# A recurrent layer and a ternary feed-forward layer on 8 cores: the fourth-quarter product of each seven ahead of the next set's first product

**Profile.** How to read it: one execution, slowest core, us unless ns; L and a number is a source line. 1 busy time by engine, 2 the same in 40 slices (tenths; PEclk the granted TensorE clock), 3 DMA queues, 4 the chain that set the end, 5 groups by cost and what they waited for, 6 DMA issues and landing times.

```text
span 1660.3 us, 26670 instructions; the slowest of 8 cores (1655.4 to 1660.3 us)
## 1 busy us (share of the span) xinstructions
PE 1626.4 (98%) x7978; PEld 754.1 (45%) x7978; DVE 941.9 (57%) x1368; ACT 871.8 (53%) x1179; POOL 791.9 (48%) x522
## 2 busy tenths in 40 slices
PE   5899999999999999999999999999999999999998
PEld 2445555544444444444444444444444444444443
DVE  2676666658875474456347445634744563474367
ACT  1356666544355636644653664465366446536633
POOL 2001111110018786856858485675858568563600
PEclk9999999999999999999999999999999999999999
DMA  9568776752446836734763673486367448636614
GB/s 297 184 218 239 232 221 212 212 169 77 126 154 179 247 107 195 233 116 125 249 202 102 186 236 116 125 251 203 99 196 229 117 129 247 203 101 189 219 41 162
DMA packets 80202, 296.49 MB, mean 179 GB/s; under 512 B 9152, under 2 KB 9280, under 8 KB 79168
## 3 DMA queue, kind: packets, MB, share of 16 engines
q1 hardware_dynamic: 77760, 285.35, 55.4%
q0 software_dynamic: 2304, 9.44, 1.7%
HBM read 286.37 MB, written 8.39 MB: 178 GB/s over the span
## 4 chain that ended last, share of the span: by engine, by line
PE 91%; POOL 3%; DMA 3%; issue 2%; ACT 0%; DVE 0%; ACTq 0%; POOLq 0%; DVEq 0%; SPq 0%
PE PS L832 40%; PE PS L919 20%; PE PS L679 15%; PE PS L772 7%; PE PS L912 3%; DMA XS<-xt 2%; PE PS L903 2%; PE PS L706 2%; DMA STG<-fu 1%; POOL S L569 1%; POOL A L564 1%; PE PS L631 1%; PE PS L633 1%; POOL S L557 0%; POOL XS L540 0%
## 5 line engine op out<-in xcount | busy, mean ns | idle before, releaser
L1393 DVE SCALAR_TENSOR_TENSOR X<-PS,RSD,X 128x512 f32<-128x512 f32 x336 | 242.0, 748 | 109.7 <-PE PS L919 103.4
L1709 ACT ACTIVATE A<-STG 128x1024 fp8e4<-128x1024 f32 x252 | 265.8, 1056 | 68.0 <-PE PS L832 40.1
L832 PE MATMUL PS<-XQ,S 128*128 128x512 f16 x992 | 234.3, 379 | 1.7 <-POOL S L557 0.9
L832 PE MATMUL PS<-XQ,A 128*128 128x512 f16 x976 | 230.6, 379 | 0.0
L832 PE MATMUL PS<-BT,A 128*128 128x512 f16 x976 | 229.3, 379 | 0.0
L557 POOL TENSOR_TENSOR S<-A,A 128x1024 fp8e4<-128x1024 fp8e4 x61 | 123.1, 2018 | 151.3 <-ACT A L1709 151.3
L832 PEld LDWEIGHTS PS<-XQ,S 128*128 128x128 fp8e4 x992 | 96.9, 98 | 119.4 <-issue 3.1
L832 PEld LDWEIGHTS PS<-BT,A 128*128 128x128 fp8e4 x976 | 95.5, 98 | 115.1
L832 PEld LDWEIGHTS PS<-XQ,A 128*128 128x128 fp8e4 x976 | 95.5, 98 | 115.2
L1335 DVE SCALAR_TENSOR_TENSOR P<-PS,P 128x512 f16<-128x512 f32 x128 | 87.1, 690 | 98.3 <-PE PS L832 89.4
L564 POOL TENSOR_TENSOR A<-A,A 128x1024 fp8e4<-128x1024 fp8e4 x61 | 122.3, 2005 | 42.8 <-ACT A L1709 42.8
(11 more groups left out here) (163 smaller groups left out, 2341.9 us busy)
## 6 DMA issues: line engine op xcount, KB each, us to landing
STG<-fg SPq DMA_DIRECT2D x128, 512.0 KB, 5.2
STG<-fu SPq DMA_DIRECT2D x128, 512.0 KB, 5.3
STG<-fd SPq DMA_DIRECT2D x122, 512.0 KB, 4.9
STG<-wo SPq DMA_DIRECT2D x32, 512.0 KB, 5.3
STG<-wf SPq DMA_DIRECT2D x30, 512.0 KB, 5.0
STG<-wi SPq DMA_DIRECT2D x30, 512.0 KB, 5.1
STG<-wg SPq DMA_DIRECT2D x30, 512.0 KB, 5.5
XS<-xt POOLq DMA_DIRECT2D x16, 576.0 KB, 25.2
```

Of the source, the lines that this page charges most:

```text
L832: mm = tensor.matmul(bank(into), tile(weights, c), moving[:, :, c, :], start=(first and c == 0), stop=(c == 7), skip_group_check=True)
L1393: return vector.scalar_tensor_tensor(x2_part(t, o), bank(from_bank), RSD[:, t:t + 1], x2_part(t, o), ALU.mult, ALU.add)
L1709: scalar.activation(dst, STG[load % SLOTS][:], AF.Sign, saturate=False).then_inc(s_free, 1)
```

**Old kernel.**

- lowest and median of the measured runs: 1662.54 us, 1837.69 us
- the profiled execution's own time: 1661.88 us
- its span, slowest core: 1660.3 us (1655.4 to 1660.3 us over the cores)
- PE busy: 1626.4 us, 98%
- ACT, DVE, POOL busy: 871.8, 941.9, 791.9 us (53%, 57%, 48%)
- PE's share of the chain that ended last: 91%
- signs of quarters on ACT (L1709, A<-STG): 252, 1056 ns each
- signs of W_d on ACT (L1709, WD<-STG): 122, 1059 ns each
- a staging load of 512 KB (fg, fu, fd), issue to landing: 5.2, 5.3, 4.9 us
- granted TensorE clock, mean of each core: 0.997 to 0.999

**Computes.**

```python
def _L0_attn_ref(x, Wi, Wf, Wg, w_norm, Wo):
    i, f, g = (jnp.einsum('bsd,ed->bse', x, W) for W in (Wi, Wf, Wg))
    a = jnp.exp(jax.nn.log_sigmoid(f))
    b = jax.nn.silu(i) * (1.0 - a)
    h = _linear_scan(a, b)                     # h[t] = a[t] h[t-1] + b[t]
    xg = h * (g * jax.nn.sigmoid(g))
    var = jnp.mean(jnp.square(xg), axis=-1, keepdims=True)
    y = xg * jax.lax.rsqrt(var + EPS) * w_norm
    return jnp.einsum('bse,de->bsd', y, Wo)

def _L0_ffn_ref(x, W_g, W_u, W_d):
    xq = activation_quant(rms_norm(x))         # whole numbers of -128..127 over s
    g = jax.nn.silu(ternary_matmul(xq, W_g))   # ternary_matmul(x, w) = x @ sign(w).T
    u = ternary_matmul(xq, W_u)
    return ternary_matmul(g * u, W_d)

x = L0_attn_x                                  # (1, 8192, 2048), f32
x = _layernorm(x + _L0_attn_ref(x, L0_attn_Wi, L0_attn_Wf, L0_attn_Wg, L0_attn_w_norm, L0_attn_Wo))
x = _layernorm(x + _L0_ffn_ref(x, L0_ffn_W_g, L0_ffn_W_u, L0_ffn_W_d))   # W_g, W_u (8192, 2048); W_d (2048, 8192)
```

**Patch.** In each set, `p4(i)` is issued ahead of `p1(i + 1)` and not behind it. On ScalarE, the copy `seed_y(i + 1)`, which waits for `p1(i + 1)`, moves behind the second sign of W_d, if the set has one, and the sign of the fourth quarter, which waits for `p4(i)`.

```diff
@@ tensor_program, the loop over the sets @@
                     p7(i + 1)
                 if not resumed:
                     p5(i)
+                p4(i)
                 if i + 1 < NW and not apart:
                     p1(i + 1)
-                p4(i)
                 p3(i)
@@ scalar_program, the loop over the sets @@
                     part(i + 2, 2)
                 if gate:
                     silu(v_g22, g, tile + 1, 1, TGP[1])
-                if i + 1 < NW and not apart:
-                    seed_y(i + 1)
                 if len(of_set) > 1:
                     wd(*of_set[1])
                 if more and not apart:
                     scalar.wait_ge(pe_p4, i + 1)
                     part(i + 2, 3)
+                if i + 1 < NW and not apart:
+                    seed_y(i + 1)
                 if gate:
                     silu(v_g21, g, tile + 1, 0, TGP[0])
                     silu(v_c12, i + 1, tile, 1, TGP[1])
```

**Effect.** New time over old: 1.0163, so slower.

The changed kernel takes 1.0163 times as long as the kernel before (95% interval 1.0151 to 1.0175), 1686.3 to 1691.6 us against 1661.3 to 1662.5 us, so about 27 us more. On both sides, and in the experiments, some executions were disturbed, with one die at a lower granted clock; all times, ratios and rows of cores given here leave them out. The profiled execution took 1686.28 us.

What follows compares the result with a forecast made beforehand. The prediction took TensorE, busy for 98% of the span, to bound the kernel. It summed 7 x 0.8 + 11 x 0.3, about 9 us, less 1 us of removed waits, and from 1662 us forecast 1669 us, between 1661 and 1684.

Steps and rivals of the forecast that it cites:

- The direction and the main mechanism: Seed copy before p6: the change removes no work but cuts slack from 3.45 to 1.73 us; 1669 us from 1662 us.
- less 1 us: TensorE's waits in the sets: about 1 us of waits removed, 0.9 us at most for GpSimd's sums.
- What bounds, and that nothing could be won: Whole kernel: TensorE bounds it, busy 98% of the span; at most 0.9 us for GpSimd's sums to win.
- Plain sets, with at most one sign of W_d, keep enough slack: Plain sets: copy ends at 811.6, p6 due at 812.42, some 0.7 us of slack if the load has landed.
- The slower end that the forecast named: Most sets: loads 0.7 us later than median hold p6 by 0.6 us or more; 33 us and over, some 1698; chance 0.07.
- Late by 0.8 us behind each of the 7 resumed sets: Sets like that of [rows 3]: two signs of 1.06 us precede the copy, so p6 starts about 0.8 us late; 7 x 0.8.
- The 11 other sets with two signs at 0.3 us, 3.3 us in all: Second set of each block and first block's: late by 0.2 to 1.2 us where the fourth quarter's load lands late; 11 x 0.3.
- the one landing that the forecast went by: Fourth quarter's load in a plain set: a load takes 5.2 us and was issued 5.8 us before.

**Why the prediction was wrong.**

The prediction was 1669 us, from 1661 to 1684 us; measured was 1.0163 times the time before, 1686.3 to 1691.6 us. The direction and the main mechanism were right; one term of the sum was far too small, and two were missing. (The terms as stated, 5.6 us for the resumed sets and 3.3 us for the others less 1 us, add up to 7.9 us and so to 1670 us.)

**The main cause.** The loss comes from ScalarE's order in 17 of the 62 sets, those with two signs of W_d: there the seed copy, for which TensorE's `p6` waits, was put behind the second sign of W_d and the fourth sign, and both wait for loads. With TensorE's order changed alone the kernel took 0.9994 times the time before (0.9983 to 1.0005). With ScalarE's order changed alone it took 1.0189 times (1.0159 to 1.0219). With both changed, but the copy ahead of the signs again in just those sets, the ratio fell from 1.0163 to 1.0040 (1.0027 to 1.0053). PE's waits for the copy, 17.3 us on the slowest core, are the largest part of the 26 us that this core gained.

**What bounds, and that nothing could be won: right.** TensorE was busy for 98% of the span before, with 0.9 us of waits for GpSimd's sums in the sets; those went, and nothing else was there to win.

**Plain sets, with at most one sign of W_d, keep enough slack: right, with the set behind two full ones as an exception.** The forecast left 0.7 us between the end of the copy and `p6`. The trace shows the copy end at 822.86 and `p6` start at 823.71, 0.85 us. Of the waits for the copy over the eight cores, 91.9 of 95.4 us lie in the sets with two signs. But with the copy put back in those, waits of up to 1.4 us show in the set right behind them, where signs wait for their loads too. The slower end that the forecast named, late landings that hold `p6` in most sets, did not come: the landings were late in few sets, and there by more.

**Late by 0.8 us behind each of the 7 resumed sets (the first of each block): right in sum, in part by luck.** All 56 such copies of the eight cores were late, with waits of 0.70 us on average, 4.9 us a core against the 5.6 us forecast. The forecast counted two signs of 1.06 us and no landing. With the loads of those sets cut in half, 55 of the 56 waits were 0.46 to 0.54 us, which is the work of the two signs; the rest of the 0.70 us is landings.

**The 11 other sets with two signs at 0.3 us, 3.3 us in all: the term that failed.** Ten of them have a moved copy (the eleventh ends the first block, where no copy moves), and they cost 6.6 us a core on average and 9.6 us on the slowest core, in waits of up to 3.0 us. No row stood behind the 0.3 us, and the one landing that the forecast went by was 5.2 us, a median of the whole kernel. But such a set issues six loads in place of five, the load of the fourth quarter goes out only when the sign of the second quarter has emptied its buffer, and two loads in a row took 7.21 and 7.35 us in the set that was traced. That could be read before the change: over the eight cores the load of the fourth quarter took 6.9 us in the median, and up to 8.8 us, in the second set of each block, against 4.1 us in plain sets. ScalarE waited for such loads even then, on the slowest core:

```profile
ACT A L1709 <- DMA STG<-fu: 19.1, 24, 3.8
```

but nothing on the critical path stood behind it. With half of the bytes moved in those sets (a part of the weights left out) the waits behind the second sets of the blocks fell from 28.6 to 3.2 us over the eight cores, and the time to 1673.7 us.

**A term that was missing: the copy `seed_z`, for which `p5` waits, 3.6 us.** The earlier fourth sign starts GpSimd's sum earlier, and in one set of each block it now runs beside VectorE's four row differences (of halves of the activations, for the down projection). This takes both halves of the change: with ScalarE's order alone these waits are 0.3 us at most on any core. Length of the differences (ns, min/median/max) after, with the sum running beside them:

```profile
L1370 DVE TENSOR_TENSOR SP<-P x28: 410/1980/2224, 550.8 to 1455.4; 128x512 f16<-128x512 f16 x28
```

and in the kernel before:

```profile
L1370 DVE TENSOR_TENSOR SP<-P x28: 410/414/1981, 554.4 to 1429.5; 128x512 f16<-128x512 f16 x28
```

One that takes 0.41 us alone takes 1.98 or 2.22 us beside a GpSimd instruction of 2.0 us, and three of four did where one had. The group went from 2.99 to 6.61 us, the accumulations behind it and the copy `seed_z` came late, and `p5` waited 0.71 us in most blocks. With GpSimd's sum held until the differences were done, in the kernel that has the seed copy back ahead of the signs in the sets with two signs, the group took 2.99 us, these waits vanished on all cores, and the time fell from 1670.7 to 1665.8 us. The Trainium skill's page "SBUF — State Buffer", section "Who interferes with whom", states that a VectorE instruction with two inputs in SBUF contends with a GpSimd instruction that reads SBUF, that the shared port pair is an exclusive lock, and that the order of issue decides who blocks. The trace agrees: 1.98 us is the length of about one GpSimd sum.

**A second missing term: the clock behind a long wait, 5.0 us.** After waits of 2.98, 2.49 and 2.34 us the next product took about 3.0 to 3.2 us in place of 1.73 us and the one behind it up to 0.4 us more, 1.7 us in all each time. The windows of two of them (length, busy times, then the granted clock, the DMA share and GB/s):

```profile
556.00:560.00 4.00, 2.67 (x8) 1.07 (x9) 1.76 (x3) 1.19 (x2) 3.01 (x2) 0.72 0.73 153
811.00:813.50 2.50, 2.50 (x8) 0.87 (x6) 0.00 (x0) 0.19 (x1) 2.36 (x2) 0.50 0.88 310
```

The second lies wholly behind its wait, and its clock of 0.50 is the half level, 1.2 GHz; the 0.72 is a mixture of that and the full level, 2.4 GHz, which is granted in an undisturbed stretch (1.00). Three falls of 1.7 us are 5.0 of the 7.9 us by which PE's busy time rose in the sets on this core. The other 2.9 us are a part of the waits: the end of a group of eight is drawn 0.16 us behind its pace (1.89 us in place of 1.73), so 0.16 us of each delay is counted as busy, and there are 18 waits more than before. This is worked out and was not tested.

**One core stood for eight.** The sum was made for one core with median landings. The cores differ, 7.4 to 17.3 us of waits for the copy, and the metric takes the worst. That this is the scatter of the landings is not shown, but the same sets wait on every core, by other amounts. The mean core span rose by 19 us, the slowest by 24 us.

**What to carry to other kernels.**

On an engine that works in order, an instruction that the critical engine waits for should stand ahead of those that wait for loads; behind them it takes over their lateness, and its slack has to be measured against the slow landings of that very stretch, on the worst core, not against the median of the kernel. The order of TensorE's products was harmless by itself (0.9994 times the time), and brought `seed_z`'s waits only together with ScalarE's: split a change of order by engine before it is judged. A long wait that is cut into the bound engine can cost more than its length: each of the three of 2.3 to 3.0 us here cost some 1.7 us on top by the lower clock.

**What was not expected of the hardware.**

A load of 512 KB landed after 7.2 to 7.4 us in one stretch of the changed kernel, where the median of such loads (of W_u) over the whole kernel is 5.8 us, and one on core 4, in the second set of a block, took 10.9 us. Loads of 256 KB, 3.3 to 3.8 us by their medians, took up to 7.1 us. VectorE's differences of two SBUF operands grew from 0.41 to 1.98 or 2.22 us beside GpSimd, in steps of whole GpSimd instructions and not by a share. And three waits of TensorE between 2.3 and 3.0 us each brought its clock to the half level for the next products, while the waits of 0.4 to 1.8 us on that core left the products behind them at 1.73 us. The length of the wait does not decide it alone: on other cores waits of 1.96, 2.02 and 2.08 us were followed by slow products, and waits of 2.15 and 2.22 us were not.
